# Key projections ahead of the value projections, and value matmuls in pairs, in an attention block on eight cores

**Profiler page.** The page is one execution under the profiler, slowest core; times in us unless marked ns, Lnnn a source line. Parts: engine busy times, 40 slices in busy tenths (PEclk is TensorE's granted clock), DMA queues, the critical chain, the costliest instruction groups (busy, mean ns, idle before and its releaser), DMA issues.

```text
span 141.8 us, 2686 instructions; the slowest of 8 cores (131.5 to 141.8 us)
## 1 busy us (share of the span) xinstructions
PE 128.5 (91%) x998; PEld 88.1 (62%) x998; DVE 73.7 (52%) x162; ACT 73.1 (52%) x168; POOL 44.7 (32%) x55
## 2 busy tenths in 40 slices
PE   5789798999999993999995999999898999999992
PEld 5679676567576441445443345435667789999990
DVE  0666988785929891466464555640000326554541
ACT  3024587515467582546366654366574684644440
POOL 6236253810069201000208932039128421300000
PEclk9999999999999998555579755555999999999998
DMA  1997009884977199997000000000000000000001
GB/s 58 248 306 246 24 0 307 172 216 153 180 181 296 18 190 150 201 441 333 7 0 0 5 0 0 0 0 5 0 2 7 0 0 0 5 0 0 16 25 39
DMA packets 5861, 13.59 MB, mean 96 GB/s; under 512 B 808, under 2 KB 2560, under 8 KB 5720
## 3 DMA queue, kind: packets, MB, share of 16 engines
q1 hardware_dynamic: 5272, 12.47, 32.0%
q10 hardware_dynamic: 576, 0.95, 2.2%
HBM read 9.10 MB, written 4.19 MB: 94 GB/s over the span
## 4 chain that ended last, share of the span: by engine, by line
PE 66%; DMA 11%; DVE 9%; POOL 5%; ACT 4%; issue 3%; SPq 0%; ACTq 0%; DVEq 0%; POOLq 0%
PE psum L963 13%; PE psum L1118 11%; PE psum L1103 11%; PE psum L1228 10%; PE psum L1064 7%; DMA k_st<-scr_k 5%; DMA scr_k<-k_lo 3%; PE psum L1136 3%; DMA qc<-in_coef 3%; PE psum L969 2%; PE psum L1069 2%; POOL k_lo L456 2%; PE psum L1077 2%; DVE xs L789 2%; PE psum L1026 1%
## 5 line engine op out<-in xcount | busy, mean ns | idle before, releaser
L841 DVE TENSOR_REDUCE half_max<-psum 128x1 f32<-128x512 f32 x64 | 40.9, 685 | 25.4 <-PE psum L1064 25.1
L696 ACT ACTIVATE prob<-psum 128x512 f32<-128x512 f32 x64 | 34.8, 596 | 28.9 <-PE psum L1103 28.8
L1103 PEld LDWEIGHTS psum<-q_st,k_st 50*128 50x128 f32 x160 | 14.2, 228 | 16.9 <-ACT prob L696 10.8
L1118 PE MATMUL psum<-prob,v_sb 128*32 128x256 f32 x192 | 21.9, 543 | 0.0
L1103 PE MATMUL psum<-q_st,k_st 50*128 50x256 f32 (+1 forms) x160 | 21.5, 370 | 0.3 <-ACT q_st L618 0.3
L1064 PE MATMUL psum<-k_st,q_st 50*128 50x512 f32 x64 | 18.7, 537 | 2.8 <-DMA k_st<-scr_k 2.7
L1228 PE MATMUL psum<-yn,f_rows 128*128 128x128 f32 x128 | 16.8, 275 | 0.0
L1228 PEld LDWEIGHTS psum<-yn,f_rows 128*128 128x128 f32 x128 | 15.6, 191 | 0.2 <-issue 0.2
L969 PE MATMUL psum<-ident 128*128 128x128 f32 x71 | 11.5, 315 | 1.6 <-POOL ident L424 1.6
L1064 PEld LDWEIGHTS psum<-k_st,q_st 50*128 50x128 f32 x64 | 8.6, 239 | 6.8 <-issue 5.2
L969 PEld LDWEIGHTS psum<-ident 128*128 128x128 f32 x71 | 9.8, 165 | 3.2 <-POOL ident L424 1.6
(11 more groups left out here) (129 smaller groups left out, 205.4 us busy)
## 6 DMA issues: line engine op xcount, KB each, us to landing
f_rows<-in_ft SPq DMA_DIRECT2D x1, 3072.0 KB, 19.2
k_st<-scr_k SPq DMA_DIRECT2D x6, 384.0 KB, 7.3
scr_k<-k_hi SPq DMA_DIRECT2D x4, 512.0 KB, 3.8
scr_k<-k_lo SPq DMA_DIRECT2D x4, 256.0 KB, 3.7
w_raw<-in_wt SPq DMA_DIRECT2D x3, 256.0 KB, 7.8
q_st<-scr_q SPq DMA_DIRECT2D x2, 288.0 KB, 5.5
x_t<-in_xt ACTq DMA_DIRECT2D x1, 512.0 KB, 6.3
x_t<-in_xt SPq DMA_DIRECT2D x1, 512.0 KB, 8.7
```

Of the source, the lines that this page charges most:

```text
L696: nc.scalar.activation(prob[:, unit % PROBS, :], score_bank(unit), ACT.Exp, scale=DH ** -0.5).then_inc(probs_ready, 1)
L841: nc.vector.tensor_reduce(out=half_max[:, g % 2, u // 2, u % 2, half:half + 1], in_=ring_bank(item), axis=AX.X, op=ALU.max).then_inc(ring_ ...
L1103: last = nc.tensor.matmul(score_bank(unit)[:, n * width:(n + 1) * width], k_st[half_rows(e), p, kt * P:(kt + 1) * P], q_st[half_rows(e), p ...
L1118: last = nc.tensor.matmul(O_BANK[SLOT * h:SLOT * (h + 1), :], v_sb[:, kt, GH * g + h, :], prob[:, units(s)[h % 2] % PROBS, i * OWN:(i + 1) ...
```

**Old kernel.**

| what | value |
|---|---|
| time, median of 3 | 143.65 us (142.47 to 144.04) |
| profiled execution, its own time | 143.59 us |
| its span, slowest core (core 7) | 141.8 us |
| busy share: PE, PEld, DVE, ACT, POOL | 91%, 62%, 52%, 52%, 32% |
| chain that ended last | PE 66%, DMA 11%, DVE 9%, POOL 5%, ACT 4%, issue 3% |
| chain on core 7, 73.1 to 79.6 us | exp, reciprocals, three POOL operations of `scale_outputs` (2.3 us), POOL split of the maxima, turn, ACT placing |
| chain on core 7 at 98.63 us | TensorE begins the fourth group |

**Computes.**

```python
x = x + L0(x, cond)
# L1:
def attention(x, Wq, Wk, Wv, Wo):
    q, k, v = ((x @ W.T).reshape(B, L, 16, 16) for W in (Wq, Wk, Wv))
    p = softmax(einsum('blhd,bmhd->bhlm', q, k) / 4)
    return einsum('bhlm,bmhd->blhd', p, v).reshape(B, L, D) @ Wo.T
def swiglu(x, gate_w, hid_w, out_w):
    return silu(x @ gate_w.T) * (x @ hid_w.T) @ out_w.T
x = x + attention(rmsnorm(x, t, ...), Wq, Wk, Wv, Wo)
return x + swiglu(rmsnorm(x, t, ...), gate_w, hid_w, out_w)
```

**Change tried.** The last two key projections, K (0, 1) and K (1, 1), go ahead of V 1, 2 and 3; GpSimd cuts the keys before it splits the maxima of group 0, and splits those of group 2 before it scales the outputs of group 0. The probabilities have eight buffers instead of four; value matmuls of two key tiles are issued together at every second step from step 3 on. Copies of outputs, sums and the first output projections move by one to two steps, and the numbers of warming transposes differ.

```diff
-PROBS = 4
+PROBS = 8
 WARM_TURNS = (6, 6, 0, 0)
-WARM_START = 6
-WARM_SLOW_STEPS, WARM_SLOW = 2, 3
+WARM_LOAD = 4
+WARM_START = 3
+WARM_STEP, WARM_SLOW = 1, 4
...
         prep = [("L0", 0), ("L0", 1), ("L0", 2), ("T", 0), ("T", 1), ("L0", 3), ("Q",), ("K", 0, 0), ("stack_q", 0),
-                ("T", 2), ("stack_k", 0, 0), ("T", 3), ("stack_q", 1), ("V", 0), ("stack_k", 0, 1), ("K", 1, 0), ("V", 1),
-                ("stack_k", 1, 0), ("stack_k", 1, 1), ("V", 2), ("K", 0, 1), ("K", 1, 1), ("V", 3)]
+                ("T", 2), ("stack_k", 0, 0), ("T", 3), ("stack_q", 1), ("V", 0), ("stack_k", 0, 1), ("K", 1, 0),
+                ("K", 0, 1), ("stack_k", 1, 0), ("stack_k", 1, 1), ("K", 1, 1), ("V", 1), ("V", 2), ("V", 3)]
...
-        SUM_STEP = 2
+        SUM_STEP = 3
...
-        project_at = {FULL + 3: 0, FULL + 4: 1, FULL + 6: 2}
-        LAST_SUM_STEP = 1
+        project_at = {FULL + 5: 0, FULL + 6: 1, FULL + 7: 2}
+        LAST_SUM_STEP = 2
+        COPY_STEP = 1
+        values_at = {s: [s - 3, s - 2] for s in range(3, FULL + 2, 2)}
+        values_at[FULL + 2] = [FULL, FULL + 1]
+        values_at.update({s: [s - 1] for s in range(FULL + 3, STEPS + 1)})
...
-        mixed = {("V", 0): (2, 0), ("stack_k", 0, 1): (0, 1), ("K", 1, 0): (2, 1), ("V", 1): (2, 0), ("V", 2): (2, 2),
-                 ("K", 0, 1): (2, 2), ("V", 3): (1, 2)}
+        mixed = {("V", 0): (2, 0), ("stack_k", 0, 1): (0, 1), ("K", 1, 0): (2, 1), ("K", 0, 1): (2, 0), ("K", 1, 1): (2, 2),
+                 ("V", 1): (2, 2), ("V", 2): (0, 1), ("V", 3): (0, 2)}
...
-            split_maxima(0)
             for _, c, j in k_order:
                 if j == 1:
                     cut_keys(c)
+            split_maxima(0)
...
             spread_recips(0)
+            split_maxima(2)
             scale_outputs(0)
-            split_maxima(2)
...
-                    keep_values(step[1])
+                    if step[1] < PARTS - 1:
+                        keep_values(step[1])
...
-                if s and s % NT == 0 and s <= FULL:
+                if s == 0:
+                    keep_values(PARTS - 1)
+                if s > NT and s % NT == COPY_STEP and s <= FULL + COPY_STEP:
                     copy_outputs(s // NT - 1)
...
                     p = rest[0]
+                    if p == 2:
+                        warm(dst, WARM_LOAD)
...
-                    if s == 0:
+                    if s == WARM_STEP:
                         wait_evacuated(pe, *last_user[7])
-                    if s < WARM_SLOW_STEPS:
                         warm(psum[:, 7, :], WARM_SLOW)
-                if 0 < s <= FULL:
-                    values(s - 1)
-                elif s > FULL:
-                    last_values(s - 1)
+                for n in values_at.get(s, ()):
+                    if n < FULL:
+                        values(n)
+                    else:
+                        last_values(n)
```

**After the run.** New time over old: 0.932, so faster.

The changed kernel took 133.75 us, median of 4 (133.05 to 134.74), against 143.54 us for the kernel before, median of 4 (142.47 to 144.04): a ratio of 0.932, 95% interval 0.914 to 0.949. It is faster by 9.8 us. The forecast was 125.5 us.

What follows compares the result with a forecast made beforehand. It took a wait for late keys and the half clock after it as the bound. Core 1's 138.3 us span less 14 gave 124.2, plus 1.8 beside it 126, less a shorter start 125.5 us; range 121 to 135.

Steps and rivals of the forecast that it cites:

- the second fall: Granted clock falling again from about 80 to 99 us; splitting the third group's maxima earlier should shorten the wait ahead.
- The earlier keys carry the sum: Keys of groups 2 and 3: landing before they are asked for near 53 us removes the 2.66 us wait and first clock fall.
- At full clock VectorE sets 1.27 us a step, and pairs add no work: Attention steps: VectorE's maxima set 1.27 us each at full clock; eight buffers and paired value matmuls add no work.
- the predicted span of 124.2: Core 1, expected to end last: span 138.3 us less 14 (11.4 from half clock, 2.7 from the wait).
- the help at the turns: Paired value matmuls and eight buffers give TensorE something to do while ScalarE places the next group's maxima; no size given.
- The clock stays up from the loop start: Attention starts at about 43.3 us as before; 18 steps behind 53 us take 23 us at full clock.
- a shorter start of one core: Start of core 1: a little off, taking the time from 126 to 125.5 us.
- one core that still falls for part of the loop: Attention loop: the more likely harm, one core still at half clock for part of it, near 134 us.
- The keys land 5 us earlier, with the same store and load times: Second half of the keys: cut done near 38 us, 5 us earlier; keys of groups 2 and 3 land near 50.5 us.
- a way to slower: Key stores meet group 1's loads, first maxima wait near 43 us, 24 steps at half clock: about 147 us; slower 0.04.
- The core that was reckoned to end last: Core 1, said to start about 5 us late and so to end last in the changed kernel.
- Half clock: Attention steps take 2.16 us at half clock, 1.27 at full; the slowest core should end 20 us earlier.

**Why the prediction was right in direction and 8 us short.**

**The main cause.** In the changed kernel the gain hangs on one exchange on GpSimd: splitting the maxima of the third head group before scaling the outputs of the first. With only this exchange undone, the changed kernel took 142.69 us, where the kernel before took 146.01 on the same chip, a gain of 3.3 us; with it the change took 133.75 against 143.54, a gain of 9.8. Undone, TensorE stood still 3.55 us at that turn and the clock fell on all eight cores; with it, no core fell there. Without the pairs it moves the time less: the new order of the keys alone took the kernel before from 146.01 to 137.93 us, and with the exchange besides, on another chip, from 144.80 to 134.35, as falls at the start of the fourth group then set the time in the profiled execution. No run made the exchange alone in the kernel before. The prediction named this exchange, but as a help against the second fall, behind the keys, and gave it no term of its own.

**"The earlier keys carry the sum": wrong for this kernel.** The prediction began with the late keys, 2.66 us of standstill and the fall of the clock behind it. That mechanism is real where values go one key tile a step: with the key order alone the kernel before came down from 146.01 to 137.93 us. In the changed kernel it isn't what counts: with the keys put back late, and all the rest of the change in place, it took 132.44 us, no worse. The trace of that run shows why: with the pairs the first values come at step 3, the clock falls at the loop start on every core, and on six of eight, slowed by this, the late keys are there when they are asked for. The other two, back at full clock, waited 1.25 and 1.06 us. One fault hid the other. In the kernel before it was the reverse: six of eight cores were still at half clock from the keys' wait when they came to the late split and waited 0.2 us at most, and the two that had recovered stood still 1.5 us and fell again.

**"At full clock VectorE sets 1.27 us a step, and pairs add no work": the first term that was mis-sized.** No work is added, but sixteen value matmuls in one go take 1.0 us of TensorE, the ring of three PSUM banks for the maxima runs dry, and VectorE waits 0.46 us in every second step. The pace is 1.47 us a step at full clock. With the new order of keys and splits but no pairs (134.35 us, where the kernel before took 144.80) it was 1.25, and the cores that kept their clock had spans of 123.5 to 124.4 us, around the predicted span of 124.2; with pairs the one core that kept its clock had 126.2 us, 2 us more. By an estimate from the two paces the 24 steps of the first three groups lose some 5 us to the pairs; these groups as a whole took only 2.4 us longer (39.7 against 37.3), so some 3 us came back. That may be the help at the turns that the prediction expected of the pairs; it is smaller than their cost.

**"The clock stays up from the loop start": the second, and the larger.** The prediction let the attention start at 43.3 us as before, which it did, and took full clock from there. Steps 0 to 2 now have no values, VectorE paces them, and on seven of eight cores the clock fell between 45 and 48 us, for 7 to 17 us. The slowest core's span was 131.3 us against 126.2 us on the core that kept its clock: 5.1 us. With transposes put between the maxima there, no core fell and the time was 130.39 us. The two terms, 2.0 and 5.1 us, make up 7.1 of the 8.25 us between forecast and time; the rest is 0.5 us taken off for a shorter start of one core and 0.7 us by which the median lies above the profiled execution. The prediction also gave a price to one core that still falls for part of the loop, near 134 us. That this meets the time is partly luck: seven cores fell, at a place that the prediction took to be safe.

**"The keys land 5 us earlier, with the same store and load times": the cut came earlier, the store took longer.** On the core that kept its clock the cut ended near 37.8 us, 4.5 us earlier, but the store behind it took 8.90 us in place of 4.71, and the keys landed at 54.04 us, 0.5 us earlier than on this core before. Over the eight cores the load behind the store was issued 0.05 to 6.7 us earlier, the most on a core that began its attention 3.5 us earlier anyway. The store now shares its time with the load of group 1's keys, issued from 33.6 us on; that this is why it took longer is not shown. The prediction named this meeting as a way to slower and left it out of its sum.

**Readings that were off and moved nothing.** The core that was reckoned to end last began its first scores 2.5 us after the slowest one (45.73 against 43.27 us), not 5; in the profiled execution of the changed kernel it began at 42.21 us, and its span was the third shortest. The last store of the keys in the kernel before had landed at 47.69 us on the slowest core; 48.07 is the start of the load. And two other cores had as much half clock as the slowest one, 37.6 us.

**Half clock.** That half-clock time is the largest loss of the kernel before was read rightly. An estimate from one execution of each: with 17 us of it in place of 38 on the slowest core, at 2.29 us a step instead of 1.47 now (two value pairs 4.59 us apart on its chain) and 2.16 instead of 1.27 before, the falls cost 17 x (2.29 - 1.47) / 2.29 = 6 us now and 38 x (2.16 - 1.27) / 2.16 = 16 us before; that difference, 10 us, is as large as the whole gain, so the waits that went and the slower pace about cancel. On the clock the Trainium skill, page "TensorE: Matmul & The Clock Gate", section "HAM oscillation — how this bites in real kernels", says that a wait for data between bursts of matmuls lets the clock drop, so that the next work starts slow. The trace agrees: 2.66 us without matmuls on the slowest core before, then half clock. Its section "A second HAM failure mode: psum-queue depth-cycling" tells of short idle times between groups that cycle through PSUM banks; the fall at the loop start, where a ring of three banks paces TensorE, looks like that case, which no run here takes further than filling the gaps.

**What stays open.** Why one core keeps its clock where seven with the same instructions lose it, and why a fall lasts from 3 to 38 us, isn't settled. No run separates the deferred values from the fewer warming transposes as what thins out the loop start, and none puts the keys back late with that start filled, where their wait should show again. It is also open whether the pairs, or the output steps moved with them, guard the start of the fourth group: with the new orders but without them two cores fell near 85 us and set the time, and in the three profiled runs of the whole change, of the change with a filled start and of the change with late keys no core fell there.

**What to carry to other kernels.**

Where a wait drops the clock, look for the next wait behind it before you count the gain: at half clock a second late arrival can be hidden, and shows only once the first is repaired. An engine off the critical path (here GpSimd, a third busy) decides by the order of its queue; put what the next stage waits for ahead of what is needed later. Issuing matmuls in larger lumps keeps the work the same, but a lump that outlasts the buffers of another engine makes that engine wait, and a stretch left thin by deferring work can cost the clock.

**What the runs showed of the hardware that was not expected.**

The clock also fell where TensorE never stood still for long: at the loop start it got one or two matmuls in each half microsecond before the fall. Nor did a given standstill bring it surely: with only the order of the keys changed all eight cores stood still 1.5 us at the turn of the third group, and six fell and two did not.

Near the end of the changed kernel a VectorE product that took 0.29 us before took 2.45 us (core 2, timeline):

```profile
100.42 2.37 POOL L508 TENSOR_TENSOR fo_lo<-f_rows,fo_hi 128x1024 fp32r<-128x1024 f32 x1
...
100.49 2.45 DVE L902 TENSOR_TENSOR ot<-ot,recips 128x128 f32<-128x128 f32 x1
```

It began 0.07 us after a GpSimd subtraction and ended 0.15 us behind it; in the kernel before it came 0.2 us after that subtraction had ended. The Trainium skill, page "SBUF — State Buffer", section "Who interferes with whom", says that a VectorE instruction with two SBUF inputs and a GpSimd instruction that reads SBUF exclude each other, the later one waiting until the first is done. The rows agree. The product stands on the chain that ended last on the slowest core, but TensorE had other matmuls until it was done and its weight loads stood idle for it 0.31 us, so little of the time seems to lie there; no run took it away.
